# Causal attention on one core: the diagonal tiles' column sums are added up on VectorE first, and the denominators are inverted as 128x16 by way of DRAM

**Profile.** The page is one execution under the profiler, slowest core; times in us unless marked ns, Lnnn a source line. Parts: engine busy times, 40 slices in busy tenths (PEclk is TensorE's granted clock), DMA queues, the critical chain, the costliest instruction groups (busy, mean ns, idle before and its releaser), DMA issues. The chain is left out here.

```text
span 3794.0 us, 56472 instructions
## 1 busy us (share of the span) xinstructions
PE 3613.7 (95%) x19984; PEld 2239.3 (59%) x19984; DVE 2349.6 (62%) x5385; ACT 1629.9 (43%) x3340; POOL 2080.0 (55%) x1604
## 2 busy tenths in 40 slices
PE   6999999999996998999999999999999999999799
PEld 5788778777774554555555554555554555554277
DVE  5445445544544333877877787778777877874043
ACT  3222222222220111655556565656555555656411
POOL 0423323324322222777867787787778677878700
PEclk9999999999996999999999999999999999999899
DMA  5232232232326996022102211220221022110076
GB/s 168 97 105 97 97 105 97 97 115 87 104 87 160 312 299 195 9 54 51 41 23 54 51 33 33 54 48 16 53 51 41 23 54 51 34 32 10 32 288 231
DMA packets 228187, 340.60 MB, mean 90 GB/s; under 512 B 65104, under 2 KB 77520, under 8 KB 227984
## 3 DMA queue, kind: packets, MB, share of 16 engines
q1 hardware_dynamic: 197232, 307.83, 27.0%
q0 software_dynamic: 17920, 12.82, 1.7%
q10 hardware_dynamic: 12832, 17.33, 1.3%
HBM read 217.21 MB, written 120.35 MB: 89 GB/s over the span
## 5 line engine op out<-in xcount | busy, mean ns | idle before, releaser
L1238 ACT ACTIVATE prb<-sps 128x512 f32<-128x512 f32 (+3 forms) x2560 | 1187.5, 539 | 782.0 <-PE sps L1336 751.1
L1261 DVE TENSOR_REDUCE mx<-mps 128x1 f32<-128x512 f32 x1440 | 939.8, 681 | 173.8 <-PE mps L1318 173.8
L1336 PE MATMUL sps<-qst,kst 97*128 97x512 f32 (+2 forms) x2560 | 960.2, 391 | 36.9 <-ACT prb L1238 24.5
L1318 PE MATMUL mps<-kst,qst 96*128 96x512 f32 (+2 forms) x2400 | 914.2, 387 | 16.7 <-DVE mx L1261 6.2
L1185 POOL TENSOR_TENSOR psum<-psum,prb 128x1024 f32<-128x1024 f32 x384 | 904.8, 2383 | 0.0
L73 POOL DMA_INDIRECT tab_s<-pay,slot x384 | 379.3, 988 | 812.8 <-DVE tokf L551 630.1
L1336 PEld LDWEIGHTS sps<-qst,kst 97*128 97x128 f32 x2560 | 478.1, 190 | 443.3 <-ACT prb L1238 254.6
L1264 DVE CUSTOM_DVE_ANT_0 mps<-mps,bias 128x256 f32<-128x256 f32 (+1 forms) x960 | 489.5, 522 | 223.6 <-PE mps L1318 223.4
L1350 PE MATMUL ops<-prb,vst 128*32 128x512 f32 (+3 forms) x5120 | 599.9, 540 | 28.8 <-POOL prb L1171 28.3
L1318 PEld LDWEIGHTS mps<-kst,qst 96*128 96x128 f32 x2400 | 452.1, 190 | 284.7 <-DVE mx L1261 166.1
L1180 POOL TENSOR_TENSOR psum<-prb 128x1024 f32<-128x1024 f32 x192 | 453.4, 2382 | 166.8 <-ACT prb L1238 166.8
(11 more groups left out here) (164 smaller groups left out, 3538.2 us busy)
## 6 DMA issues: line engine op xcount, KB each, us to landing
wgu<-in_e_gu SPq DMA_DIRECT2D x32, 1408.0 KB, 9.3
qst<-q_hi_s SPq DMA_DIRECT2D x128, 256.0 KB, 4.5
x_sb<-in_x SPq DMA_DIRECT2D x16, 1024.0 KB, 7.7
xn_s<-xn SPq DMA_DIRECT2D x16, 1024.0 KB, 5.1
y_sb<-in_x SPq DMA_DIRECT2D x16, 1024.0 KB, 5.3
q_hi_s<-qk_hi SPq DMA_DIRECT2D x16, 1024.0 KB, 4.2
q_lo_s<-qk_lo SPq DMA_DIRECT2D x16, 1024.0 KB, 6.6
base<-y_sb SPq DMA_DIRECT2D x16, 1024.0 KB, 4.3
```

Source lines behind the costliest of these rows:

```text
L1238: nc.scalar.activation(prb[:, (2 * k + h // 2) % RP, h % 2, q0:CH], sps[:, (GROUP * k + h) % R, q0:CH], ACT.Exp, scale=SCALE).then_inc(exp ...
L1261: V.tensor_reduce(mx[:, h * NKT + qt, j:j + 1], mps[:, n % R, 0:wr], AX.X, ALU.max).then_inc(mred_done, 1)
L1318: M(out[:, 0:w], qst[p][0:R3, h, qt * P:(qt + 1) * P], kst[p][0:R3, k0:k0 + w], start=True, stop=True).then_inc(m_done, 1)
L1336: M(sps[:, u % R, q0:CH], kst[p][0:R3 + 1, kt * P:(kt + 1) * P], qst[p][0:R3 + 1, h, j * CH + q0:(j + 1) * CH], start=True, stop=True).the ...
```

**Timings so far.**

| | before |
|---|---|
| median of 3 runs | 3795.96 us (3794.65 to 3798.4) |
| the profiled execution | 3795.71 us, span 3794.0 us |
| TensorE matmul busy | 3613.7 us (95%) |
| VectorE busy | 2349.6 us (62%) |
| POOL busy | 2080.0 us (55%) |
| ScalarE busy | 1629.9 us (43%) |

**Computes.**

```python
# x: (4, 2048, 512) f32, 16 query heads of 32, 4 key/value heads (GROUP = 4 query heads each)
xn = _layernorm(x)
q = (xn @ Wq).reshape(B, S, N_KV, GROUP, HEAD_DIM)
k = (xn @ Wk).reshape(B, S, N_KV, HEAD_DIM)
v = (xn @ Wv).reshape(B, S, N_KV, HEAD_DIM)
scores = jnp.einsum('bqkgd,bskd->bkgqs', q, k) * scale
scores = jnp.where(causal, jnp.finfo(scores.dtype).min, scores)
attn = jax.nn.softmax(scores, axis=-1)
out = jnp.einsum('bkgqs,bskd->bqkgd', attn, v).reshape(B, S, N_EMBD)
return x + out @ Wo + _L0_ffn_ref(xn, ...)
```

**Modification.** VectorE adds the diagonal tiles `r` = 1, 2, 3 of a block, each over the columns that it has, into `dsum`; TensorE then makes the column sums of a block's diagonal once, behind the last tile: over columns 128 to 511 from `dsum`, and over columns 0 to 127 from tile 0 alone. SyncE stores one row of each head's denominators to DRAM, loads the 2048 values as 128x16, VectorE inverts them in one instruction, and SyncE stores them and loads them back, each head's row repeated over its 32 partitions. The normalization comes three steps later than before. On POOL the fourth addition of a sum of four, where it meets a diagonal step, is spread: the first pair's stays, the second pair's goes one step later, behind that step's selections. The weights in `work` are set anew, and ScalarE waits for three more steps' outputs before it writes over a block's first diagonal tile.

```diff
--- before.py
+++ after.py
@@ -1061,6 +1061,10 @@
         rden = two("rden", [P, CH])
         out = two("att", [P, CH])
         ones = sb("ones_b", [P, HD])
+        EL = GROUP * CH // P
+        dsm = two("dsm", [P, EL])
+        rsm = two("rsm", [P, EL])
+        dsum = sb("dsum", [P, 2, 2, CH])
         sps = ps("sps", [P, R, CH])
         mps = ps("mps", [P, R, CH])
         ops = ps("ops", [P, CH])
@@ -1078,7 +1082,12 @@
         ones_done = sem("ones_done")
         num_done = sem("num_done")
         den_done = sem("den_done")
-        rden_done = sem("rden_done")
+        den_out = sem("den_out")
+        dsm_in = sem("dsm_in")
+        rsm_done = sem("rsm_done")
+        rec_out = sem("rec_out")
+        rden_in = sem("rden_in")
+        dadd_done = sem("dadd_done")
         att_done = sem("att_done")
 
 
@@ -1090,8 +1099,13 @@
         NF = len(fours)
         ADDS = 6
         DUE = 9
+        INVERTED, SCALED = LAG + 4, LAG + 7
         diag = [n for n, (j, kt, r) in enumerate(steps) if r >= 0]
         lasts = [n for n, (j, kt, r) in enumerate(steps) if r == 3]
+
+        def fourth(f, pr):
+
+            return f + 4 + (pr if f + 4 in diag else 0)
 
 
         pieces = maxima_pieces()
@@ -1100,11 +1114,18 @@
         M1 = 37
 
 
-        work = [1.0 * (CH - max(r, 0) * P) + (1.1 if steps[k - LAG][2] < 0 else 1.6) *
-                (CH - max(steps[k - LAG][2], 0) * P) + CH for k, (j, kt, r) in enumerate(steps)][:M1]
+        work = [1.0 * (CH - max(r, 0) * P) + 1.1 * (CH - max(steps[k - LAG][2], 0) * P) + CH
+                for k, (j, kt, r) in enumerate(steps)][:M1]
         for k in range(M1):
-            if any(k - LAG - 1 - part in lasts for part in range(NT)) or LAG <= k < LAG + NT:
-                work[k] -= 400
+            if k - LAG in lasts or k == LAG - 1:
+                work[k] += 1.1 * CH
+            for r in (1, 2, 3):
+                if k and steps[k - 1][2] == r:
+                    work[k] -= 230 * (NT - r)
+            if k == 0:
+                work[k] -= 230
+            if k - INVERTED in lasts or k == INVERTED - 1:
+                work[k] -= 100
         cost = [64 + piece[5] for piece in pieces]
 
         def upto(k):
@@ -1133,10 +1154,26 @@
                 sp.dma_start(a[:, j * CH:(j + 1) * CH], out[j % 2][:]).then_inc(att_out, 16)
                 sp.wait_ge(att_out, 16 * (bg * JC + j + 2))
 
+            def invert(i, p, j):
+
+                n = (2 * i + p) * JC + j
+                sp.wait_ge(den_done, n + 2)
+                for h in range(GROUP):
+                    sp.dma_start(t["den"][j % 2, h:h + 1], den[j % 2][HD * h:HD * h + 1, :]).then_inc(den_out, 16)
+                sp.wait_ge(den_out, 16 * GROUP * (n + 1))
+                sp.dma_start(dsm[j % 2][:], t["den"][j % 2].rearrange("h (c e) -> (h c) e", e=EL)).then_inc(dsm_in, 16)
+                sp.wait_ge(rsm_done, n + 1)
+                sp.dma_start(t["rec"][j % 2].rearrange("h (c e) -> (h c) e", e=EL), rsm[j % 2][:]).then_inc(rec_out, 16)
+                sp.wait_ge(rec_out, 16 * n + 16)
+                for h in range(GROUP):
+                    sp.dma_start(rden[j % 2][HD * h:HD * (h + 1), :],
+                                 t["rec"][j % 2, h:h + 1].to_broadcast([HD, CH])).then_inc(rden_in, 16)
+
             sp.sem_inc(att_out, 16)
             for i in range(BG // 2 - 1):
                 for p in range(2):
                     for j in range(JC - 1):
+                        invert(i, p, j)
                         store(i, p, j)
                     for c in range(JC):
 
@@ -1144,24 +1181,26 @@
                         load_qk(sp, t, att, i + 1, p, c)
                     sp.wait_ge(pv_done, (2 * i + p) * NK + NK + 8)
                     load_v(sp, t, att, i + 1, p)
+                    invert(i, p, JC - 1)
                     store(i, p, JC - 1)
             for p in range(2):
                 for j in range(JC):
+                    invert(BG // 2 - 1, p, j)
                     store(BG // 2 - 1, p, j)
 
         @block.gpsimd
         def _(pool):
             def normalize(bg, j):
 
-                pool.wait_ge(rden_done, NT * (bg * JC + j + 1))
+                pool.wait_ge(rden_in, 16 * GROUP * (bg * JC + j + 1))
                 pool.wait_ge(att_out, 16 * (bg * JC + j))
                 nc.gpsimd.tensor_tensor(out[j % 2][:], num[j % 2][:], rden[j % 2][:], ALU.mult).then_inc(att_done, 1)
 
             def group(bg, prev):
                 for k in range(NK):
-                    if k - LAG - NT - 1 in lasts:
-                        normalize(bg, lasts.index(k - LAG - NT - 1))
-                    if prev and k == LAG + NT:
+                    if k - SCALED in lasts:
+                        normalize(bg, lasts.index(k - SCALED))
+                    if prev and k == SCALED - 1:
                         normalize(bg - 1, JC - 1)
                     if steps[k][2] >= 0:
                         q0 = steps[k][2] * P
@@ -1179,10 +1218,11 @@
                                 pool.wait_ge(ones_done, 2 * G + pr + 1)
                                 nc.gpsimd.tensor_tensor(acc4, prb[:, (2 * f + pr) % RP],
                                                         prb[:, (2 * (f + 1) + pr) % RP], ALU.add).then_inc(add_done, 1)
-                            elif k in (f + 3, f + 4):
-                                pool.wait_ge(exp_done, bg * NU + GROUP * (k - 1) + 2 * pr + 2 + R)
-                                pool.wait_ge(add_done, ADDS * G + 2 * (k - f - 3) + pr + 1)
-                                nc.gpsimd.tensor_tensor(acc4, acc4, prb[:, (2 * (k - 1) + pr) % RP],
+                            elif k == f + 3 or k == fourth(f, pr):
+                                n = f + 2 if k == f + 3 else f + 3
+                                pool.wait_ge(exp_done, bg * NU + GROUP * n + 2 * pr + 2 + R)
+                                pool.wait_ge(add_done, ADDS * G + 2 * (n - f - 2) + pr + 1)
+                                nc.gpsimd.tensor_tensor(acc4, acc4, prb[:, (2 * n + pr) % RP],
                                                         ALU.add).then_inc(add_done, 1)
 
             pool.sem_inc(att_done, 2)
@@ -1227,8 +1267,9 @@
                     for chunk in ended:
                         take_outputs(*chunk)
 
-                    act.wait_ge(pv_done, bg * NK + k + 1)
                     kk = k - RP // 2
+                    first_diag = steps[kk % NK][2] == 0
+                    act.wait_ge(pv_done, bg * NK + k + 1 + (NT - 1 if first_diag else 0))
                     gi = [n for n, f in enumerate(fours) if f <= kk % NK < f + 4]
                     if gi and (kk >= 0 or prev):
                         taken = (2, 2, 4, 6)[kk % NK - fours[gi[0]]]
@@ -1268,28 +1309,47 @@
                 dve.wait_ge(mred_done, bg * MI + NM + R)
                 V.tensor_reduce(neg[:], mx[:], AX.X, ALU.max, negate=True).then_inc(mred_done, 1)
 
-            def invert(bg, j, part):
-
-                if part == 0:
-                    dve.wait_ge(den_done, bg * JC + j + 2)
-                cols = slice(part * P, (part + 1) * P)
-                V.reciprocal(rden[j % 2][:, cols], den[j % 2][:, cols]).then_inc(rden_done, 1)
+            def invert(bg, j):
+
+                dve.wait_ge(dsm_in, 16 * (bg * JC + j + 1))
+                V.reciprocal(rsm[j % 2][:], dsm[j % 2][:]).then_inc(rsm_done, 1)
+
+            def add_diagonal(bg, k):
+
+                j, _, r = steps[k]
+                q0 = r * P
+                for pr in range(2):
+                    dve.wait_ge(sel_done, bg * 2 * len(diag) + 2 * diag.index(k) + pr + 1)
+                    tile = prb[:, (2 * k + pr) % RP, :, q0:CH]
+                    if r == 1:
+                        if pr == 0 and bg + j:
+                            dve.wait_ge(pv_done, 8 + bg * NK + (lasts[j - 1] + 1 if j else 0))
+                        so_far = prb[:, (2 * (k - 1) + pr) % RP, :, q0:CH]
+                    else:
+                        dve.wait_ge(dadd_done, 6 * (bg * JC + j) + 2 * (r - 2) + pr + 1)
+                        so_far = dsum[:, pr, :, q0:CH]
+                    V.tensor_tensor(dsum[:, pr, :, q0:CH], so_far, tile, ALU.add).then_inc(dadd_done, 1)
 
             def group(bg, p, nxt, prev=True):
                 for k in range(NK):
-                    if nxt:
-                        for n in quota(k):
-                            reduce(bg + 1, 1 - p, n)
-                        if k == MFIN:
-                            negate(bg + 1)
-                    for part in range(NT):
-                        if k - LAG - 1 - part in lasts:
-                            invert(bg, lasts.index(k - LAG - 1 - part), part)
-                        if prev and k == LAG + part:
-                            invert(bg - 1, JC - 1, part)
+                    todo = list(quota(k)) if nxt else []
+                    for n in todo[:len(todo) // 2]:
+                        reduce(bg + 1, 1 - p, n)
+                    if k and steps[k - 1][2] > 0:
```

(40 more changed lines are left out.)

**Outcome.** Run time went up by 3.0%.

| | before | after |
|---|---|---|
| median, the two side by side, 8 runs each | 3796.13 us | 3907.74 us |
| range | 3789.53 to 3801.39 us | 3899.57 to 3923.05 us |
| profiled execution, span | 3794.0 us | 3892.7 us |
| TensorE matmul busy | 3613.7 us | 3658.3 us |
| VectorE busy | 2349.6 us | 2495.0 us |

The changed kernel is slower: ratio 1.0296, 95% interval 1.0278 to 1.0314. The first scores of the attention stage start at 1512.6 us before and 1513.5 us after, and SyncE's first issue of the output projection comes at 3596.9 and 3695.9 us, so practically all of the difference (98.1 of 98.7 us) arose in the attention stage.

The account below looks back on a forecast made before the run. TensorE was taken to set the pace, until VectorE or POOL comes up behind it. The terms 120 - 5 - 5 - 20 - 20 = 70 us gained gave 3726 us, range 3660 to 3795.

Parts of the forecast that it names:

- what is given back: Attention stage: losses set against TensorE's saving of 120 us, namely 5, 5, 20 and 20 us.
- its rival: VectorE's additions and POOL's 2383 ns sums hold each other up, 384 waits of about 0.8 us: 3830 us; slower, chance 0.11.
- The price of the additions: VectorE gets 384 additions at 0.958, 0.693 and 0.43 us by size, 266 us, in place of 240.2 us of reciprocals.
- VectorE's idle time: VectorE's load stays as it is while the stage gets shorter: 79% busy becomes about 85%.
- The rest of the sum: Terms other than VectorE's 20 us hold-up of the maxima: 120 us saved, less 5, 5 and 20 us.
- column-sum matmuls off TensorE: Diagonal of the attention stage: of 188.2 us, 50 to 75 us remain, so 113 to 140 leave, taken as 120.
- the end of the stage: Last head group loses 5 us of the saving, as TensorE is less busy; last block's DRAM trips add about 5 us.
- more waiting of TensorE for selections: POOL's sums delay its selections; TensorE's 28.3 us of waiting for them should rise by 20 us at a faster pace.
- The row that the prediction read: Profile between 2220 and 2480 us: TensorE busy 253.0 of 260 us at full granted clock, so it sets the pace.

**Why the prediction was wrong.**

The prediction was 3726 us (3660 to 3795), faster; measured were 3907.74 us against 3796.13 us, 3.0% slower.

- **The main cause.** VectorE's new additions read two tiles in SBUF while POOL's sums read SBUF too, and then an addition waits, inside its own duration. The 128 additions of 768 elements took 1796 ns on average, 4.9 us at worst. With each addition replaced by a one-input operation of the same size at the same place they took 946 ns, and the kernel took 3766.78 us, 141 us less than the changed kernel. With the additions kept and POOL's sums left out they took 1057 ns, and the kernel took 3761.0 us. The Trainium skill (SBUF — State Buffer, "Who interferes with whom") states that a VectorE instruction with two SBUF inputs contends with a GpSimd (POOL) instruction that reads SBUF, and that a `tensor_reduce` does not on trn2; both runs agree, with 946 and 1057 ns against 1796. The other way round it is POOL's selections that show it: they took 490 ns on average in place of 409, and the longest took 1182 ns in place of 453. POOL's sums kept their length, with a median of 2383 ns before and after. An output in SBUF does not bring it about by itself: VectorE's old reciprocals, with one input and an output of 128 elements in SBUF, never took more than 954 ns beside the same sums.
- **The step that failed: what is given back.** The prediction had VectorE hold up the row maxima, and with them TensorE, by 20 us; contention stood only in its rival, and its sum had nothing for it. With only the additions left out the changed kernel took 3690.53 us, so the additions cost 217 us (3907.74 less 3690.53): 141 by contention, and 76, what is left, by their plain length and place. They stand in one queue with the row maxima, in bursts of 3.5 and 5.6 us in two places of the trace (two additions each), against three PSUM buffers of maxima. TensorE's waits for these buffers in the attention stage were 11.1 us before, 69.3 us in the changed kernel, 37.1 us with the one-input operations and 2.4 us without the additions.
- **The price of the additions: mis-sized.** They were priced at 266 us by two-input operations of other stages, where POOL does no arithmetic. Measured are 358.6 us (225.0 + 85.3 + 48.3). The forms of 512 and 256 elements came out as priced (704 and 415 ns against 693 and 430); that of 768 took 1796 ns in place of 958.
- **VectorE's idle time did not help.** It was busy 82% of the time between 1700 and 3500 us, about as forecast (85%). Yet with the old reciprocals back on it, 236.6 us in place of 16.0, the kernel took 4140.05 us, 232 us more. VectorE's busy time grew by 290 us, since the 768-element additions lengthened to 2466 ns.
- **The rest of the sum: right in size, by two misses that partly cancel.** Without VectorE's hold-up the prediction's terms were 120 us of column-sum matmuls off TensorE, less 10 us at the end of the stage, less 20 us for more waiting of TensorE for selections, so 90 us gained. Without the additions the kernel was 105.5 us faster than before (3690.53 against 3796.03 us beside it). The matmuls fell by 108.1 us and not 120, from 188.2 to 80.1 us: the passes that are kept cost more than the 50 to 75 us forecast, since a pass of 128 columns takes 274 ns, over half of the 495 ns of 384 columns. The trace of before showed this already, with 273 and 497 ns. The waits for selections fell, from 28.3 to 5.8 us in that run and to 18.9 us in the changed kernel, where the prediction had them rise; no run shows which part of the change did this. As a whole TensorE was busy 81.7 us less and idle 26.9 us less than before; why its busy time fell by less than the 108.1 us is open.
- **A term that the sum did not have: the clock.** The row that the prediction read had a clock of 1.00, and it priced all of TensorE's work at that. In one place of the changed kernel's trace two waits of TensorE, of 0.46 and 1.06 us, are followed by some 7 us at the lower level (1.2 GHz). The same 18960 matmuls kept TensorE busy 126 us longer than in the run without the additions (3658.3 and 3532.0 us), and it was idle 81 us longer (234.4 and 153.4 us); together that is the 207 us between the two profiled executions. Granted clock times length gives an estimate of what the lower clock costs over the span: (1 - 0.954) x 3892.7 = 179 us with the additions and (1 - 0.981) x 3685.4 = 70 us without, 109 us more. No run held the clock up and kept the waits, so what the clock costs by itself is an estimate.
- **The removed matmuls did not bring the clock down.** Without the additions, but with those matmuls gone, the granted clock was 1.00 between 1700 and 3400 us.
- **The end of the stage: right in size.** POOL's longest wait before a normalization, that of the last block, went from 8.54 to 15.52 us, 7 us where 5 were forecast for the last block's trips through DRAM.
- **The DRAM path: not a cost here, though it can be.** Alone on the kernel before it took 50 us more, 3846.01 us, by a wait in VectorE's queue once in each head group, 3.77 us in the one read. The shares of the maxima differed there too, and no run tells the two apart. In the changed kernel VectorE waits for that load 12.6 us in 13 places between 1700 and 3500 us, and without the path and its shares the kernel took the 232 us more named above.
- **The order on POOL: no effect resolved.** With the second pair's fourth additions back at their old place it took 3897.95 us, ratio 1.0276 against 1.0296, with overlapping intervals. The 768-element additions then took 1388 ns, 2.58 us at most, but VectorE waited 44 us longer for selections before them.
- **The rival.** The prediction named one way to slower, additions and sums that hold each other up, with a chance of 0.11 and a time of 3830 us. It was the right mechanism, of another shape: it expected 384 waits of about 0.8 us, and only the 128 additions of 768 elements were lengthened, by 838 ns on average, yet the kernel came out 78 us above that time. The trace of before could not show it, since no two-input VectorE operation on SBUF ran beside POOL's arithmetic. It was weighed by that absence, when the plan put 384 such operations beside POOL's 576 sums.

**What to carry to other kernels.**

When an operation moves to another engine, price it beside what will run at the same time, not by the same operation in a quiet stage; two SBUF inputs on VectorE beside SBUF work on POOL are the case to look for, and a one-input stand-in of the same size shows the price in one run. An engine at 80% can still hold up the busy one, if its queue holds bursts longer than the buffers between the two can bridge; the next question is then what the burst costs in TensorE's clock. Passes that are kept are priced by their own width, as a quarter of the columns took 46% of the time here (273 against 600 ns for 128 and 512 columns). Work that is put off to a store and a load should have no other wait ahead of it in the issuing queue.

**What the runs showed of the hardware.**

- An addition on VectorE that takes 0.94 us at best lasted up to 4.9 us, longer than any single operation of POOL in the stage (2.6 us): it was held across more than one of them. In the one shown, a selection was running when it began, and a sum and further selections followed before it ended. With POOL's sums left out the longest took 1.19 us.
- Additions lengthened POOL's selections (453 ns at most before, 1182 after), but not its sums (2446 ns at most before and 2414 after, for those that add to a partial sum), as far as the profile's rough spans of POOL tell.
- The wait is not shown as idle time: it is inside the instruction's duration. Only the spread of shortest, median and longest (943, 1152 and 4918 ns) and the mean by form show it.
- Two waits of TensorE of 0.46 and 1.06 us within 2.9 us, in a stretch that had run at full clock since 2220 us, were followed by about 7 us at half clock: 0.54 and 0.78 in the stretches from 2275 to 2285 us. A wait doesn't always do it: one of 1.25 us that ended at 2234.58 us left the granted clock at 1.00.
